# Column-group matmuls, VectorE chains as stages of their own, and another stage order in a four-block image kernel

## The diff under test

The values product of the softmax attention, which ran two halves of 512 columns in two of four 32-column groups of TensorE, runs four quarters of 256 columns in all four; the product of stage mix runs as four quarters of 128 columns in four groups in place of 512 columns in one. VectorE's part of sample becomes a stage of its own (blend), its nine-tap chain of project becomes depth with a place for each tap, and turn and deltas are split likewise (ratio, sweep). ORDER is another list, with the same greatest lag of 4. Semaphore raises are merged, one for a run of instructions in place of one each. The fourth corner's weight is computed by VectorE in corners, so GpSimd issues only gathers. The input stays in one of two buffers, and its second load (xres) is gone. Two reductions of 512 columns in maxima become one of 1024. The two halves of the attention's result are kept in the buffer E in place of Y.

```diff
...
 ORDER = [
-    ("conv1", 1, 14, 1), ("weigh", 2, 3, 1), ("quads", 3, 1, 1), ("conv1", 1, 15, 1), ("weigh", 2, 4, 1),
-    ("conv1", 1, 16, 1), ("quads", 3, 2, 1), ("sample", 4, 3, 1), ("indices", 3, 0, 1), ("conv1", 1, 17, 1),
-    ("weigh", 2, 5, 1), ("mix", 4, 0, 1), ("conv2", 1, 0, 1), ("weigh", 2, 6, 1), ("index", 3, 0, 1),
-    ("conv2", 1, 1, 1), ("sample", 4, 4, 1), ("weigh", 2, 7, 1), ("sample", 4, 5, 1), ("conv2", 1, 2, 3),
-    ("split_x", 0, 0, 1), ("attend", 2, 0, 1), ("conv2", 1, 5, 2), ("attend", 2, 1, 1), ("conv2", 1, 7, 1),
-    ("sample", 4, 6, 1), ("attend", 2, 2, 1), ("conv2", 1, 8, 8), ("sample", 4, 7, 1), ("conv2", 1, 16, 1),
-    ("mean", 2, 0, 1), ("conv2", 1, 17, 1), ("residual", 1, 0, 1), ("mix", 4, 1, 1), ("keys", 0, 0, 4),
-    ("deform", 4, 0, 1), ("keys", 0, 4, 4), ("variance", 2, 0, 1), ("norms", 0, 0, 1), ("taps", 1, 0, 2),
-    ("deform", 4, 1, 1), ("keyvalue", 0, 0, 1), ("corners", 3, 0, 1), ("tapsum", 1, 0, 1), ("fold", 0, 0, 1),
-    ("tapsum", 1, 1, 1), ("fold", 0, 1, 1), ("project", 2, 0, 1), ("taps", 1, 2, 1), ("numerator", 0, 0, 2),
-    ("deltas", 2, 0, 1), ("numerator", 0, 2, 1), ("tapsum", 1, 2, 1), ("scan", 2, 0, 1), ("turn", 0, 0, 1),
-    ("carry", 3, 0, 1), ("turn", 0, 1, 1), ("maxima", 1, 0, 2), ("conv1", 0, 0, 2), ("resize", 2, 0, 1),
-    ("conv1", 0, 2, 2), ("maxima", 1, 2, 2), ("conv1", 0, 4, 3), ("hidden", 2, 0, 1), ("conv1", 0, 7, 1),
-    ("maxima", 1, 4, 2), ("conv1", 0, 8, 2), ("maxima", 1, 6, 2), ("hidden", 2, 1, 1), ("conv1", 0, 10, 3),
-    ("maxrow", 1, 0, 1), ("offset", 2, 0, 1), ("conv1", 0, 13, 1), ("weigh", 1, 0, 1), ("sample", 3, 0, 1),
-    ("offset", 2, 1, 1), ("sample", 3, 1, 1), ("weigh", 1, 1, 2), ("quads", 2, 0, 1), ("sample", 3, 2, 1)]
+    ("conv1", 1, 9, 3), ("maxrow", 2, 0, 1), ("blend", 4, 2, 1), ("offset", 3, 0, 1), ("blend", 4, 3, 1),
+    ("conv1", 1, 12, 1), ("weigh", 2, 0, 1), ("conv1", 1, 13, 1), ("offset", 3, 1, 1), ("conv1", 1, 14, 1),
+    ("weigh", 2, 1, 1), ("quads", 3, 0, 1), ("weigh", 2, 2, 1), ("quads", 3, 1, 1), ("weigh", 2, 3, 1),
+    ("quads", 3, 2, 1), ("sample", 4, 2, 1), ("weigh", 2, 4, 1), ("sample", 4, 3, 1), ("conv1", 1, 15, 1),
+    ("indices", 3, 0, 1), ("index", 3, 0, 1), ("conv1", 1, 16, 1), ("weigh", 2, 5, 1), ("conv1", 1, 17, 1),
+    ("weigh", 2, 6, 1), ("blend", 4, 4, 1), ("mix", 4, 0, 1), ("conv2", 1, 0, 2), ("blend", 4, 5, 1), ("weigh", 2, 7, 1),
+    ("split_x", 0, 0, 1), ("sample", 4, 4, 1), ("conv2", 1, 2, 3), ("attend", 2, 0, 1), ("conv2", 1, 5, 1),
+    ("sample", 4, 5, 1), ("attend", 2, 1, 1), ("conv2", 1, 6, 2), ("blend", 4, 6, 2), ("attend", 2, 2, 1),
+    ("conv2", 1, 8, 7), ("mean", 2, 0, 1), ("conv2", 1, 15, 1), ("sample", 4, 6, 1), ("variance", 2, 0, 1),
+    ("conv2", 1, 16, 2), ("corners", 3, 0, 1), ("sample", 4, 7, 1), ("residual", 1, 0, 1), ("project", 2, 0, 1),
+    ("keys", 0, 0, 1), ("mix", 4, 1, 1), ("keys", 0, 1, 4), ("deform", 4, 0, 1), ("keys", 0, 5, 2), ("deform", 4, 1, 1),
+    ("keys", 0, 7, 1), ("depth", 2, 0, 5), ("norms", 0, 0, 1), ("taps", 1, 0, 2), ("depth", 2, 5, 2),
+    ("keyvalue", 0, 0, 1), ("blend", 3, 0, 1), ("carry", 3, 0, 1), ("tapsum", 1, 0, 1), ("fold", 0, 0, 1),
+    ("depth", 2, 7, 2), ("tapsum", 1, 1, 1), ("fold", 0, 1, 1), ("taps", 1, 2, 1), ("blend", 3, 1, 1),
+    ("numerator", 0, 0, 3), ("deltas", 2, 0, 1), ("tapsum", 1, 2, 1), ("ratio", 0, 0, 2), ("sweep", 2, 0, 1),
+    ("turn", 0, 0, 2), ("sample", 3, 0, 1), ("maxima", 1, 0, 1), ("sample", 3, 1, 1), ("scan", 2, 0, 1),
+    ("resize", 2, 0, 1), ("maxima", 1, 1, 1), ("conv1", 0, 0, 2), ("maxima", 1, 2, 1), ("conv1", 0, 2, 4),
+    ("hidden", 2, 0, 1), ("maxima", 1, 3, 1), ("conv1", 0, 6, 1), ("maxima", 1, 4, 1), ("conv1", 0, 7, 1),
+    ("maxima", 1, 5, 1), ("conv1", 0, 8, 1), ("maxima", 1, 6, 1), ("hidden", 2, 1, 1), ("maxima", 1, 7, 1)]
 LAST_LAG = 4
...
+        MIXED = (slice(96, 128), slice(64, 96))
...
+        def pairs(buf, bank):
+
+            if len(buf.shape) == 2:
+                return buf[:].rearrange("p (h k t) -> p h k t", h=2, k=2)[:, :, bank, :]
+            return buf[:].rearrange("p (h k t) n -> p h k t n", h=2, k=2)[:, :, bank, :, :]
...
-            sp.dma_start(xin[:], x[0]).then_inc(S["x_in"], 16)
+            sp.dma_start(xin[:, 0, :], x[0]).then_inc(S["x_in0"], 16)
...
-                    sp.wait_ge(S["xl_sb"], i)
-                    sp.dma_start(xin[:], x[i]).then_inc(S["x_in"], 16)
-                b = i - 1
-                if 0 <= b < B:
-                    if b:
-                        sp.wait_ge(S["x1_sb"], 2 * b)
-                    sp.dma_start(xres[:], x[b]).then_inc(S["xres_in"], 16)
+                    if i >= 2:
+                        sp.wait_ge(S["x1_sb"], 2 * (i - 1))
+                    sp.dma_start(xin[:, i % 2, :], x[i]).then_inc(S[("x_in0", "x_in1")[i % 2]], 16)
...
             def indices(b, _):
                 wait(pool, "table_in", 16 * b + 16)
                 wait(pool, "ix_sb", b + 1)
-                wait(pool, "wq_sb", 3 * b + 3)
                 for t in range(T):
                     wait(pool, "sm_sb", T * (b - 1) + t + 1)
                     for k in range(NT):
-                        m = nc.gpsimd.tensor_tensor(wq[b % 2][:, t, k, 3:4], ay[b % 2][:, 1, t, k:k + 1],
-                                                    wt1[b % 2][:, t, 2 * k + 1:2 * k + 2], ALU.mult)
-                        if k == NT - 1:
-                            m.then_inc(S["wq3_sb"], 1)
                         pool.indirect_dma_start(G[:, t, k, :], None, tables[b % 2], bass.IndirectOffsetOnAxis(
                             ap=ix[b % 2][:, NT * t + k:NT * t + k + 1], axis=0)).then_inc(gathered[t], 16)
...
                 def values(j):
-                    for half in range(2):
-                        wait(pe, "e_sb", 2 * (T * b + j) + half + 1)
-                        group = 32 * ((j + 2 * half) % 4)
-                        m = mm(PC[group:group + 32, half * HALF:(half + 1) * HALF], f1T[:, j, :],
-                               rows(E[:, j % 2, :], half), start=j < 4, stop=j >= 4)
-                    m.then_inc(S["pv_ps"], 1)
+                    wait(pe, "e_sb", 2 * (T * b + j) + 2)
+                    for q in range(4):
+                        group = 64 * (q % 2) + 32 * ((j + q // 2) % 2)
+                        s = slice(q * QUARTER, (q + 1) * QUARTER)
+                        m = mm(PC[group:group + 32, s], f1T[:, j, :], E[:, j % 2, s], start=j < 2, stop=j >= T - 2)
+                    if j == T - 1:
+                        m.then_inc(S["pv_ps"], 1)
...
                     wait(pe, "U_sb", b + 1)
                     for t in range(T):
-                        m = mm(PA[:, t * 32:(t + 1) * 32], U[:, 128 * t:128 * (t + 1)], w("gsum"), start=True, stop=True)
+                        bank = t // 2 % 2
+                        s = slice(64 * bank, 64 * bank + 64)
+                        c0 = HALF * bank + 64 * (t // 4) + 32 * (t % 2)
+                        m = mm(PA[:, c0:c0 + 32], U[s, 128 * t:128 * (t + 1)], w("gsum")[s, :], start=True, stop=True)
                     m.then_inc(S["us_ps"], 1)
                 if part == 1:
                     wait(pe, "mixT_sb", b + 1)
                     for t in range(T):
                         m = nc.tensor.transpose(PC[0:32, 128 * t:128 * (t + 1)], mixT[:, t, :], ident)
-                        if t % 4 == 3:
-                            m.then_inc(S["mix_ps"], 1)
+                    m.then_inc(S["mix_ps"], 1)
                 if part == 2:
+                    wait(pe, "mixed_sb", b + 1)
                     for half in range(2):
-                        wait(pe, "mixed_sb", 2 * b + half + 1)
-                        mm(rows(PA, half), w("coT")[96:128, :], rows(mixed, half), start=True, stop=True).then_inc(S["co_ps"], 1)
+                        s = MIXED[half]
+                        m = mm(rows(PA, half), w("coT")[s, :], rows(E[s, 1, :], half), start=True, stop=True)
+                    m.then_inc(S["co_ps"], 1)
...
             def mix(b, half):
                 wait(pe, "sT_sb", T * b + 4 * half + 4)
                 for g in range(3):
-                    m = mm(PS[0:CB, :], w("w2T")[0:96, g * CB:(g + 1) * CB], sT[:, g, :], start=g == 0, stop=g == 2)
+                    for q in range(4):
+                        m = mm(PS[CB * q:CB * q + CB, 0:128], w("w2T")[0:96, g * CB:(g + 1) * CB], sT[:, g, 128 * q:128 * q + 128],
+                               start=g == 0, stop=g == 2)
                 m.then_inc(S["dcn_ps"], 1)
...
-            def project(b, _):
-                wait(dve, "ypad_sb", 2 * b + 2)
-                for tap in range(9):
-                    src = ypad[:, tap // 3:tap // 3 + h2, tap % 3:tap % 3 + w2]
-                    if tap == 0:
-                        v.tensor_scalar(image(y1, w2), src, vec("dwk", 0), None, ALU.mult).then_inc(S["y1_sb"], 1)
-                    else:
-                        wait(dve, "y1_sb", 9 * b + tap)
```

(135 more changed lines are left out.)

198 lines of the change are left out of this document (94 added, 104 removed).

## The program it belongs to

```python
# x: (8, 128, 32, 32) f32; four blocks in a row, each on the output of the one before
def L0(x):   # linear attention, two dense 3x3 convolutions, gate
    Q, K, V = (einsum('oc,bcn->bon', w, xf) + b for w, b in qkv)
    Qn, Kn = Q / norm(Q, axis=1), K / norm(K, axis=1)
    ...      # agg_dom, denom
    wv = (V.sum(-1)[:, :, None] + einsum('bnk,bkc->bcn', Qt, einsum('bkn,bcn->bkc', Kn, V))) * denom[:, None, :]
    h = conv3x3(conv3x3(rw @ wv + rb, c1w) + c1b, c2w) + c2b
    return h * x + x
def L1(x):   # three dilated depthwise convs to 16 channels, 1024 x 1024 softmax attention
    Mpam = softmax(einsum('bci,bcj->bij', Fp2, Fp3), axis=-1)
    return x + conv1x1(einsum('bcj,bij->bci', Fp1, Mpam), co_w, co_b)
def L2(x):   # group norm, 2x2 mean, 1x1 projection, depthwise 3x3, silu
    ...      # scans along rows and columns, both ways; gate; 1x1; bilinear resize
    return x + y
def L3(x):   # 1x1 to 32 channels; deformable 3x3 convolution; 1x1 back
    samp = bilinear(h, y, x) * sigmoid(mask)   # 9 taps x 4 corners per pixel, at computed places
    h = relu(bn2(einsum('bckhw,ock->bohw', samp, w2) + b2))
    return relu(bn3(conv1x1(h, w3)) + x)
```

## Baseline

| | |
|---|---|
| median of 3 runs | 1458.94 us (1452.87 to 1465.26) |
| profiled execution, its own time | 1468.43 us |
| span of the profile | 1466.5 us |
| busy PE / DVE / ACT / POOL | 922.5 / 631.6 / 489.9 / 755.4 us |
| starts of the 8 table writes | 253.2, 428.3, 596.1, 766.7, 937.2, 1100.9, 1220.2, 1301.0 us |
| PE busy from 583 to 730 us, and granted clock | 91.0 of 147 us, 0.74 |
| PE busy from 1320 us to the end, and granted clock | 31.1 of 147 us, 0.52 |

### One profiled run, no edit

The page is one execution under the profiler, slowest core; times in us unless marked ns, Lnnn a source line. Parts: engine busy times, 40 slices in busy tenths (PEclk is TensorE's granted clock), DMA queues, the critical chain, the costliest instruction groups (busy, mean ns, idle before and its releaser), DMA issues.

```text
span 1466.5 us, 11289 instructions
## 1 busy us (share of the span) xinstructions
PE 922.5 (63%) x3582; PEld 544.5 (37%) x3582; DVE 631.6 (43%) x1269; ACT 489.9 (33%) x942; POOL 755.4 (52%) x1168
## 2 busy tenths in 40 slices
PE   4798979842899418963499427993299647453022
PEld 3565555531546205532255224451155323120000
DVE  4244464220765218531476216662275454531221
ACT  3052355212363314440254213642144434320000
POOL 3000000886018860588208880288507886888883
PEclk8799979855799658985599756996599758555555
DMA  3000000332002520134002530023102422333321
GB/s 118 15 15 0 30 0 8 78 48 41 0 19 43 91 37 1 35 72 67 15 7 44 91 47 1 24 42 77 31 0 48 62 42 45 58 58 46 58 44 35
DMA packets 31404, 58.43 MB, mean 40 GB/s; under 512 B 9697, under 2 KB 18801, under 8 KB 31089
## 3 DMA queue, kind: packets, MB, share of 16 engines
q0 software_dynamic: 18432, 37.79, 17.9%
q1 hardware_dynamic: 12912, 19.92, 3.9%
HBM read 48.88 MB, written 8.79 MB: 39 GB/s over the span
## 4 chain that ended last, share of the span: by engine, by line
PE 39%; issue 13%; POOL 13%; another core or an unknown queue 13%; DVE 12%; ACT 8%; DMA 1%; POOLq 0%; DVEq 0%; SPq 0%; ACTq 0%
PE PD L313 16%; POOL G L299 10%; PE PC L451 4%; PE PS L554 2%; PE PA L462 2%; ACT Y L650 2%; POOL wq L295 2%; DVE G L1080 1%; PE PC L424 1%; POOL wt L295 1%; PE PD L369 1%; PE PS L548 1%; DVE kvt L865 1%; PE PA L411 1%
## 5 line engine op out<-in xcount | busy, mean ns | idle before, releaser
L299 POOL DMA_INDIRECT G<-quad_table_odd,ix x288 | 295.8, 1027 | 43.8 <-issue 42.8
L299 POOL DMA_INDIRECT G<-quad_table,ix x288 | 292.0, 1014 | 46.1 <-issue 45.5
L295 POOL TENSOR_TENSOR wq<-ay,wt 128x1 f32<-128x1 f32 x288 | 77.3, 268 | 394.5 <-DMA quad_table<-work 389.1
L313 PE MATMUL PD<-attn,c 128*128 128x512 f32 x864 | 258.0, 441 | 6.9 <-DVE attn L881 5.3
L313 PEld LDWEIGHTS PD<-attn,c 128*128 128x128 f32 x864 | 166.9, 202 | 87.9 <-issue 42.8
L295 POOL TENSOR_TENSOR wt<-ay,wt 128x1 f32<-128x1 f32 x288 | 78.7, 273 | 204.5 <-DMA quad_table_odd<-work 199.3
L548 PE MATMUL PS<-wt,sm 128*96 128x128 f32 x192 | 38.5, 317 | 134.1 <-DVE sm L1086 132.5
L501 PE MATMUL PT<-work,wt 128*128 128x256 f32 x16 | 8.7, 644 | 135.5 <-DVE work L990 127.2
L739 ACT ACTIVATE sT<-PS 96x384 f32<-96x384 f32 x64 | 31.0, 484 | 187.2 <-PE PS L548 185.2
L548 PEld LDWEIGHTS PS<-wt,sm 128*96 128x96 f32 x192 | 22.9, 143 | 165.5 <-issue 159.6
L713 ACT ACTIVATE S<-PT,bnb,bns 32x512 f32<-32x512 f32 x64 | 49.4, 772 | 87.3 <-PE PT L512 73.2
(11 more groups left out here) (219 smaller groups left out, 1660.2 us busy)
## 6 DMA issues: line engine op xcount, KB each, us to landing
G<-quad_table,ix POOLq DMA_INDIRECT x288
G<-quad_table_odd,ix POOLq DMA_INDIRECT x288
xin<-in_x SPq DMA_DIRECT2D x8, 512.0 KB
xres<-in_x SPq DMA_DIRECT2D x8, 512.0 KB
out_x<-res SPq DMA_DIRECT2D x8, 512.0 KB
quad_table<-work SPq DMA_DIRECT2D x4, 561.0 KB
quad_table_odd<-work SPq DMA_DIRECT2D x4, 561.0 KB
wt<-in_weights SPq DMA_DIRECT2D x1, 1334.0 KB, 6.4
```

The costliest lines, as they stand in the source:

```text
L295: m = nc.gpsimd.tensor_tensor(wq[b % 2][:, t, k, 3:4], ay[b % 2][:, 1, t, k:k + 1], wt1[b % 2][:, t, 2 * k + 1:2 * k + 2], ALU.mult)
L299: pool.indirect_dma_start(G[:, t, k, :], None, tables[b % 2], bass.IndirectOffsetOnAxis(ap=ix[b % 2][:, NT * t + k:NT * t + k + 1], axis=0 ...
L313: m = mm(out, lhsT(i), rhs(j), start=start and n == 0, stop=stop and n == 2)
```

## Expected

Three engines' waits for one another bound the middle, gathers alone the end. 1459 less 125 (five periods), 15 (fill) and 50 (drain) gave about 1269 us; expected 1265 us, between 1180 and 1365, with 0.90 for faster by over 1%.

## Measured

Change in run time: +10.9%.

The changed kernel takes 1619.72 us (median of 10 runs, 1612.23 to 1624.29) where the kernel before took 1459.51 us (10 runs): the ratio is 1.109, with a 95% interval of 1.106 to 1.113. The profiled execution took 1615.16 us, with a span of 1613.1 us. The runs of one kernel fall into a faster and a slower group some per cent apart, so every ratio here compares runs of the faster group alone, while the times are medians of all runs.

A forecast was written before the change was run, and what follows sets the result against it.

The forecast's parts named there:

- the gain of 50 us: In the drain, the last two images' gathers, freed of GpSimd's products, would save some 50 us.
- at the end gathers alone set the time: At the end of the run gathers alone bound the kernel: the last image's 72 take 104 us.
- nothing is saturated in the middle of the run: Between two table writes, 170.6 us apart, TensorE is busy about 105 us and GpSimd about 98 us.
- the three engines' waits for one another in the order of the list: In the middle of the run these waits set the period, 170.6 us between table writes.
- the nine-tap chain would stop costing 17 us an image: TensorE's wait ahead of line 501 for VectorE's chain, 135.5 us in all; 15 of 17 us an image given back.
- The fill before the first table: The stretch before the first table write, which may give 15 us.
- the column groups would give 4 us an image: On TensorE, column groups can halve the values product, 70.3 us in all or 9 us an image: 4 us saved.
- a period would fall by 25 us to 145: In the middle, shorter waits and the values product together cut each period by about 25 us; 125 us over five.
- 140 us come from list, chains and groups: Savings outside the drain: 125 us over five undisturbed periods and 15 us in the fill before the first table.
- 72 gathers without products would take about 78 us: An image's gathers on GpSimd in the drain would take about 78 us in place of 104.
- The way to the other side that the prediction named: New list makes blend or tile transposes wait for gathers: period 180 us, about 1490 us; 0.07 for slower by over 1%.

## Review

### Why the prediction was wrong

The prediction was 1265 us; the kernel took 1619.72 us, 11% more than before.

The main cause is a step that the prediction did not have. It counted taking GpSimd's 72 small products per image out from between the gathers as a plain saving of GpSimd's time: 78 us for an image's gathers in place of 104, and 50 us over the two images of the drain. What it did was to let the gathers follow at 1.25 us, and at that pace the other engines see TensorE's results tens of microseconds late. In the trace after the change VectorE starts 28.9 us after the mean's matmul has ended, and ScalarE 44.5 us after its transposes; VectorE and ScalarE wait, TensorE then waits for them, and TensorE is busy 28.5 us of a 91.8 us burst, at a granted clock of 0.64 of full speed against 0.87 in the rest of the period. Two opposite runs show that this is the cause: with one useless product of GpSimd put back ahead of each gather the changed kernel took 1249.75 us, and the old list without its products, with nothing else of the change, went from 1457.11 to 1648.62 us on the same chip.

Most of the loss lies where the prediction saw the gain of 50 us. From the first table write to the sixth the kernel took 847.7 us before and 908.0 after, from the sixth to the eighth 200.2 before and 347.6 after. There the kernel before ran its last bursts one behind the other, as the prediction says (at the end gathers alone set the time). After the change GpSimd stood idle for 93 and 72 us ahead of the last two bursts, for tables that the held-up engines had not yet written, and from the first gather of these two images to the last went 258.7 us in place of 217.4. With the useless product put back, the same list wrote its last two tables within 212.4 us of its sixth. (The fill, and what follows the last table, became shorter by 24 and 37 us.)

- That nothing is saturated in the middle of the run: right, although between two table writes TensorE is busy 112.5 us and GpSimd 91.3 of 170.6 us and not 105 and 98. That the three engines' waits for one another in the order of the list set the period: right in part only. In the kernel before, 13% of the chain that ended last already stood under a releaser that the profile could not name, and after the change 41%; the prediction has no term for it. With one gather in nine, all waits of the list kept and 9.3 us of such waits, the new list had a period of 103.2 us.
- That the nine-tap chain would stop costing 17 us an image: right for this wait. It fell from 135.5 to 27.2 us over 8 images, 13.5 us an image of the 15 forecast. The fill before the first table gave 24 us of the 15 forecast.
- That the column groups would give 4 us an image: right in kind. The values product fell from 70.3 to 43.3 us, 3.4 us an image. The product of mix fell from 56.0 to 18.5 us, which the sum did not have.
- That a period would fall by 25 us to 145, and 140 us come from list, chains and groups: the direction holds once the gathers are slowed, and the size was too small. With products at their old place in the stream the new list has a period of 117.9 us against 168.1, and the kernel is 15% faster than before. How much of this is the list's own work, and how much is that it suffers less from late results than the old list (192.9 us of waits without a named releaser against 362.5), these runs do not part.
- That 72 gathers without products would take about 78 us: too small. They take 91.8 us, since a gap of 0.30 us follows each gather of 0.95 us, where 0.15 us of idle time went with each product. So even the last image's gathers saved GpSimd 12 us and not 25.
- The way to the other side that the prediction named, the new list waiting for gathers in each iteration, gave a period of 180 us and 1490 us. The period came out at 182 us, which is luck: the list was not to blame, since it had 117.9 us with products put back.

The warning stood in the trace before. The kernel before has 362.5 us of waits whose releaser the profile could not name, many of them inside its gather bursts. Two of them, both on semaphores that TensorE alone raises:

```profile
ACT Y L650 <- remote: 84.4, 11, 18.6
...
DVE m L837 <- remote: 53.5, 4, 39.1
```

On one core such a wait cannot be another core's doing, and asking which engine raises the semaphore would have led to TensorE. That the pace of the gathers was behind it, that trace alone did not show.

What is still open is where on the chip the results are held. The ends of matmuls in the trace are modelled, so it cannot be told whether a matmul itself ended late in these bursts or only its raise. Gathers spaced by waits for every third to land (2.12 us a gather) had next to no late results without any product, so it is the pace and not the kind of instruction in between; at 1.34 us a gather, with a product ahead of every third, results were still late. The trace has one hint. The landings of the 576 gathers raise semaphores too, 16 times a gather, 9216 times in all. After the change the trace holds 1613 of these raises, before it 4247, with two products ahead of each gather 7926, with waits for every third to land 8344. That fits a crowding of raises, but whether the missing ones were merged or only not recorded is not shown, and no run tests it. A kernel that gathers the same rows by fewer, larger transfers was not tried.

The Trainium skill, "TensorE: Matmul & The Clock Gate", section "The cost: per-tile semaphore tail", puts what a matmul's raise costs at tens of nanoseconds. The trace agrees in size where gathers are slower: with a product ahead of each gather VectorE started 0.04 us after the mean's matmul. In the bursts after the change the same hand-off took 28.9 us, and there the measurement decides.

The Trainium skill, "Perfetto Trace Analysis", section "DMA Instruction — SWDGE (GPSIMD)", says that the recorded end of such a transfer is the end of descriptor generation and not of the data movement. The trace agrees: where GpSimd waited for every third gather to land, it stood up to 5.2 us for data after gathers recorded at 1.0 us each.

### What to carry to other kernels

In this kernel a long run of back-to-back indirect gathers was not free for engines that do not touch it. When work is taken out from between gathers, look in the gather stretches at the delay between a matmul's recorded end and the start of its consumer, before and after. If it grows, try to slow the gathers: here a small product ahead of each (1.56 us a gather) was worth 23% against none, while a wait that paced them to 2.12 us made GpSimd the limit. Whether gathers of another size do the same, no run here shows. And a wait with an unnamed releaser on a single core is a finding, not noise: follow its semaphore to the engine that raises it.

### What the runs showed of the hardware that was not expected

- With a gather of 128 rows issued every 1.25 us, results of TensorE reached the other engines 28.9 and 44.5 us late, while VectorE's reached TensorE within 0.06 us in the same stretch. Over all bursts after the change half of TensorE's recorded raises were more than 2 us late, and none of VectorE's or ScalarE's was. At a mean of 1.68 us a gather no such wait was left.
- Gathers back to back left a gap of 0.30 us each. A product of 0.20 us between two gathers, with 0.15 us idle, made them only 0.10 us further apart (1.35 us against 1.25 by the median distance of two starts; by the mean over a burst 1.56 against 1.27, since some products and gathers took longer).
